# A hybrid block on one core: Mamba's input weights split inside the first expert stage, a ring of three experts, loops written out, no GpSimd drain

### Which function is being tuned?

```python
x = x + attention(layernorm(x), w_qkv, w_out)          # 16 heads, window 128
x = x + ffn(layernorm(x), gate_w, w1, w2)              # 8 experts, top 2, inner 352, SiLU gate
x = x + mamba(layernorm(x), in_proj_w, conv_w, ...)    # in_proj 512 -> 2320 columns
x = x + ffn(layernorm(x), gate_w, w1, w2)              # the same experts

def ffn(h, gate_w, w1, w2):
    topw, sel = top_k(softmax(h @ gate_w.T), 2); topw /= topw.sum(-1)
    g, u = split(h @ w1[e].T); out = sum_e combine[:, e] * ((silu(g) * u) @ w2[e].T)

def mamba(x, in_proj_w, ...):
    z, xBC, dt = split(x @ in_proj_w.T)                # 1024, 1280, 16 columns
    xBC = silu(causal_conv4(xBC)); y = ssd_scan(...) + D * x_ssm
    y = y * silu(z); return (y / rms(y) * norm_w) @ out_proj_w.T
```

### What was edited?

Five things change. The ring holds three experts instead of four, and the arithmetic that finds a slot's place in it goes from a bit mask to two comparisons. The freed SBUF holds the high half of Mamba's input weights; the rest half is written over the raw weights. The load of the raw weights is cut into 16 DMAs and follows the third expert's load; in slots 18 to 25 of moe_a ScalarE and VectorE split one eighth of the columns (1160 elements per partition) at the end of a slot, and the nine splits in Mamba with their waits are gone. Mamba's turns, and the slots on ScalarE and VectorE, are written out instead of looped. The blocks of the slots, in moe_a and in moe_b, are closed without GpSimd's queue drain.

```diff
@@ -48,7 +48,7 @@
 WE = W1E + W2E
-RING, CHUNK = 4, (W1E + W2E) // 8
+RING, CHUNK = 3, (W1E + W2E) // 8
...
@@ -163,6 +164,9 @@
         self.w_in_raw = rounded(self, "w_in_raw", self.w_in_at, KD, WIN_COLS, dt=F32)
+        self.w_high_at = self.w_in_at - KD * WIN_COLS
+        self.w_in_parts = (rounded(self, "w_in_high", self.w_high_at, KD, WIN_COLS),
+                           rounded(self, "w_in_rest", self.w_in_at, KD, WIN_COLS))
         self.wqkv, self.att_work_at = cut(self.arena, self.att_at, KD, 3 * D)
...
@@ -1023,8 +1028,11 @@
-            link(nc.vector.tensor_copy(owner, owner_f))
-            link(nc.vector.tensor_scalar(place_in_ring, owner, RING - 1, None, ALU.bitwise_and))
+            link(nc.vector.tensor_scalar(turn_f, owner_f, float(RING), -float(RING), ALU.is_ge, ALU.mult))
+            link(nc.vector.tensor_scalar(again_f, owner_f, float(2 * RING), -float(RING), ALU.is_ge, ALU.mult))
+            link(nc.vector.tensor_tensor(turn_f, turn_f, again_f, ALU.add))
+            link(nc.vector.tensor_tensor(turn_f, turn_f, owner_f, ALU.add))
+            link(nc.vector.tensor_copy(place_in_ring, turn_f))
...
@@ -1073,7 +1081,7 @@
     from_rows, to_rows = from_rows.bitcast(U32), to_rows.bitcast(U32)
-    assert at <= core.w_in_at
+    assert at <= core.w_high_at, at - core.w_high_at
     picked, placed = sem("index_read"), sem("index_to")
...
@@ -1082,20 +1090,23 @@
     assert SLOTS % 2
-    gate_made, mixer_in = sem("gate_made"), sem("mixer_in")
-    with nc.Block() as block:
+    gate_made, mixer_in, mixer_high, mixer_rest = sem("gate_made"), sem("mixer_in"), sem("mixer_high"), sem("mixer_rest")
+    mixer_parts = [slice(j * (WIN_COLS // 8), (j + 1) * (WIN_COLS // 8)) for j in range(8)]
+    mixer_slots = {18 + j: j for j in range(8)} if in_w is not None else {}
+    with nc.Block(no_gpsimd_drain=True) as block:
         @block.sync
...
                 if e == RING and in_w is not None:
-                    sp.dma_start(core.w_in_raw, in_w).then_inc(mixer_in, 16)
+                    for k in range(KD):
+                        for first in range(0, WIN_COLS, WIN_PART):
+                            part = slice(first, first + WIN_PART)
+                            sp.dma_start(core.w_in_raw[:, k, part], in_w[:, k, part]).then_inc(mixer_in, 16)
                 if e >= RING:
...
                 load_expert(core, sp, w_split, e, weights_in)
-            if in_w is not None:
-                sp.wait_ge(mixer_in, 16)
             sp.wait_ge(weights_in, 16 * EXPERTS)
...
@@ -1158,26 +1169,23 @@
-            def step(s, par):
-                act_out(s, par)
-                gated(s + 1, 1 - par)
-                turned(s + 2, par)
-                result(s, par)
+            def mixer_split(j):
+                act.wait_ge(mixer_in, 16 * 4 * KD)
+                c = mixer_parts[j]
+                nc.scalar.activation(core.w_in_parts[0][:, :, c], core.w_in_raw[:, :, c], ACT.Copy).then_inc(mixer_high, 1)
...
-            for par in range(2):
-                step(par, par)
-            with act.Fori(1, loops) as i:
-                for par in range(2):
-                    step(2 * i + par, par)
-            step(last - 2, 0)
-            act_out(last - 1, 1)
-            gated(last, 0)
-            result(last - 1, 1)
-            act_out(last, 0)
-            result(last, 0)
+            for s in range(SLOTS):
+                act_out(s, s % 2)
+                if s < last:
+                    gated(s + 1, 1 - s % 2)
+                if s < last - 1:
+                    turned(s + 2, s % 2)
+                result(s, s % 2)
+                if s in mixer_slots:
+                    mixer_split(mixer_slots[s])
...
@@ -1199,24 +1207,24 @@
-            def step(s, par):
-                rest_of_act(s, par)
-                product(s + 1, 1 - par)
-                rest_of_rows(s + 2, par)
+            def mixer_split(j):
+                dve.wait_ge(mixer_high, j + 1)
+                c = mixer_parts[j]
+                nc.vector.tensor_tensor(core.w_in_parts[1][:, :, c], core.w_in_raw[:, :, c], core.w_in_parts[0][:, :, c],
+                                        ALU.subtract).then_inc(mixer_rest, 1)
...
             product(0, 0)
-            for par in range(2):
-                step(par, par)
-            with dve.Fori(1, loops) as i:
-                for par in range(2):
-                    step(2 * i + par, par)
-            step(last - 2, 0)
-            rest_of_act(last - 1, 1)
-            product(last, 0)
-            rest_of_act(last, 0)
+            for s in range(SLOTS):
+                rest_of_act(s, s % 2)
+                if s < last:
+                    product(s + 1, 1 - s % 2)
+                if s < last - 1:
+                    rest_of_rows(s + 2, s % 2)
+                if s in mixer_slots:
+                    mixer_split(mixer_slots[s])
...
@@ -1360,18 +1366,15 @@
     dtT, at = cut(arena, at, PAIR)
+    zs, at = cut(arena, at, 2, INNER)
+    decays, at = cut(arena, at, H, BLK)
+    xs, at = cut(arena, at, INNER)
+    xskip, at = cut(arena, at, INNER)
+    xdt, at = cut(arena, at, INNER)
+    xlast, at = cut(arena, at, INNER)
+    y, at = cut(arena, at, INNER)
+    xo, at = cut(arena, at, D)
     scored_at = at
-    late = core.w_in_at
-    zs, late = cut(arena, late, 2, INNER)
-    decays, late = cut(arena, late, H, BLK)
-    xs, late = cut(arena, late, INNER)
-    xskip, late = cut(arena, late, INNER)
-    xdt, late = cut(arena, late, INNER)
-    xlast, late = cut(arena, late, INNER)
-    y, late = cut(arena, late, INNER)
-    xo, late = cut(arena, late, D)
-    assert late <= core.left
     small = bank[2]
...
@@ -1421,13 +1421,10 @@
-        def turns(eng, one_turn):
-            one_turn(0, 0)
-            with eng.Fori(0, (TURNS - 2) // 2) as j:
-                one_turn(2 * j + 1, 1)
-                one_turn(2 * j + 2, 0)
-            one_turn(LAST, 1)
+        def turns(one_turn):
+            for i in range(TURNS):
+                one_turn(i, i % 2)
...
@@ -1472,7 +1469,7 @@
             turn(0, first=True)
-            with sp.Fori(1, TURNS - 2) as i:
+            for i in range(1, TURNS - 2):
                 turn(i)
...
@@ -1606,7 +1597,7 @@
-                return core.keep[:, bass.ds(i % TURNS_PER_BATCH, 1)]
+                return core.keep[:, i % TURNS_PER_BATCH:i % TURNS_PER_BATCH + 1]
...
@@ -1779,26 +1765,14 @@
             dve.wait_ge(a_ready, 2)
+            convolve(link, 0, 0)
             magnitudes(link, 0)
-            split(5)
+            convolve(link, 0, 1)
             time_steps(link, 0, 0)
-            convolve(link, 0, 0)
-            split(6)
-            convolve(link, 0, 1)
-            split(7)
-            convolve(link, 0, 2)
-            split(8)
-            convolve(link, 0, 3)
-            convolve(link, 0, 4)
-            dve.wait_ge(w_rest, len(columns))
-            turn(link, 0, 0, first=True)
-            with dve.Fori(0, (TURNS - 2) // 2) as j:
-                link = Chain(dve, chains[1], j, 70)
-                turn(link, 2 * j + 1, 1)
-                turn(link, 2 * j + 2, 0)
-                link.end()
-            link = Chain(dve, chains[2])
-            turn(link, LAST, 1, front=False)
+            for unit in range(2, UNITS):
+                convolve(link, 0, unit)
+            for i in range(TURNS):
+                turn(link, i, i % 2, first=(i == 0), front=(i < LAST))
             mean_of(TILES - 1)
...
@@ -1961,31 +1931,24 @@
-            for b in range(UNITS):
-                split(b)
             act.wait_ge(rows_here, 96)
...
             turned_steps_out(0)
+            conv_in(0, 1)
             e_mags(0)
-            split(5)
-            conv_in(0, 1)
-            split(6)
             conv_out(0, 0, 0)
             conv_in(0, 2)
-            split(7)
             conv_out(0, 1, 0)
             conv_in(0, 3)
-            split(8)
             conv_out(0, 2, 0)
...
             conv_out(0, 4, 0)
-            act.wait_ge(w_rest, len(columns))
             gate(0, 0)
-            turns(act, turn)
+            turns(turn)
             turned_out(TILES - 1)
...
@@ -2193,20 +2156,17 @@
                 turn_rows(par, par)
-            pe.wait_ge(w_rest, 1)
             channels(0, 0)
...
             for unit in range(1, UNITS):
-                pe.wait_ge(w_rest, unit + 1)
                 channels(0, unit)
...
                     steps_by_row(0)
-            pe.wait_ge(w_rest, len(columns))
             gate_rows(0, 0, 0, cin_ready, 4)
...
             pe.wait_ge(mag_ready, 1)
-            turns(pe, turn)
+            turns(turn)
             turn_y(TILES - 1)
```

More of the change, by code:

```diff
@@ L58 @@
 WIN_COLS = 2 * INNER + 2 * STATE + MHEADS
+WIN_PART = WIN_COLS // 4
 class Chain:
@@ L956, in sort_rows @@
     owner_f, at = cut(arena, at, SLOTS)
-    owner, at = cut(arena, at, SLOTS)
-    owner = owner.bitcast(I32)
+    turn_f, at = cut(arena, at, SLOTS)
+    again_f, at = cut(arena, at, SLOTS)
+    assert 2 * RING < EXPERTS <= 3 * RING
```

(25 more changed lines are left out.)

### Where does the old version spend its time?

The page is one execution under the profiler, slowest core; times in us unless marked ns, Lnnn a source line. Parts: engine busy times, 40 slices in busy tenths (PEclk is TensorE's granted clock), DMA queues, the critical chain, the costliest instruction groups (busy, mean ns, idle before and its releaser), DMA issues. The chain is left out here.

```text
span 1756.5 us, 35608 instructions
## 1 busy us (share of the span) xinstructions
PE 1524.9 (87%) x11778; PEld 1248.2 (71%) x11794; DVE 901.2 (51%) x2062; ACT 716.4 (41%) x1777; POOL 635.8 (36%) x625
## 2 busy tenths in 40 slices
PE   3999999997497999955999989998999857999996
PEld 3787778876396889945767667666776447888995
DVE  3677677774521222217677675875867552222221
ACT  2666666664031222224544454543455202222221
POOL 5556555653032435422232222322223202343542
PEclk9999999998698999987999999998999968999998
DMA  5255445544489785432000101001000136987543
GB/s 199 96 189 195 147 165 187 198 152 150 150 268 343 203 246 93 77 49 71 13 31 19 49 20 32 31 20 38 31 19 19 38 114 219 302 238 211 91 79 43
DMA packets 92316, 212.38 MB, mean 121 GB/s; under 512 B 6944, under 2 KB 6944, under 8 KB 90656
## 3 DMA queue, kind: packets, MB, share of 16 engines
q1 hardware_dynamic: 74576, 166.58, 27.0%
q0 software_dynamic: 17472, 40.90, 12.0%
q10 hardware_dynamic: 144, 3.15, 0.5%
HBM read 136.94 MB, written 73.66 MB: 120 GB/s over the span
## 5 line engine op out<-in xcount | busy, mean ns | idle before, releaser
L1243 PE MATMUL bank<-ring,halves 128*128 x1872 | 336.2, 329 | 7.0 <-DVE halves L1199 7.0
L1243 PEld LDWEIGHTS bank<-ring,halves 128*128 128x128 f32 x1872 | 306.9, 191 | 14.7 <-issue 8.2
L493 POOL TENSOR_TENSOR arena<-arena 128x1024 f32<-128x1024 f32 x64 | 123.8, 1934 | 146.3 <-DVE arena L569 144.6
L1624 DVE SCALAR_TENSOR_TENSOR arena<-arena 128x256 f32<-128x256 f32 x240 | 139.8, 625 | 13.1 <-ACT arena L1840 10.3
L1154 ACT ACTIVATE arena<-bank 128x512 f32<-128x512 f32 x78 | 46.7, 598 | 234.6 <-DMA mid_rows<-arena 83.9
L1509 POOL TENSOR_TENSOR arena<-arena 128x1024 f32<-128x1024 f32 x16 | 31.5, 1968 | 274.5 <-ACT arena L1891 247.1
L689 ACT ACTIVATE arena<-arena 128x256 f32<-128x256 f32 x256 | 126.4, 499 | 1.1 <-DVE arena L561 1.1
L768 PE MATMUL bank<-arena 128*128 128x128 f32 x1024 | 124.4, 281 | 1.7 <-ACT arena L670 0.8
L768 PEld LDWEIGHTS bank<-arena 128*128 128x128 f32 x1024 | 118.4, 194 | 7.6 <-issue 2.6
L2097 PE MATMUL bank<-arena 128*128 128x512 f32 x256 | 116.3, 608 | 1.2 <-ACT arena L1884 1.2
L1144 ACT ACTIVATE halves<-bank 128x512 fp32r<-128x512 f32 x78 | 46.6, 597 | 162.4 <-PE bank L1228 162.4
(11 more groups left out here) (261 smaller groups left out, 3288.6 us busy)
## 6 DMA issues: line engine op xcount, KB each, us to landing
ring<-expert_halves SPq DMA_DIRECT2D x16, 4352.0 KB, 18.4
expert_halves<-expert_high SPq DMA_DIRECT2D x16, 1088.0 KB, 8.5
expert_halves<-expert_rest SPq DMA_DIRECT2D x16, 1088.0 KB, 10.9
arena<-in_w_dram SPq DMA_DIRECT2D x8, 1088.0 KB, 7.0
normalised_rows<-arena SPq DMA_DIRECT2D x33, 256.0 KB, 2.0
arena<-in_x_dram SPq DMA_DIRECT2D x32, 256.0 KB, 2.8
arena<-mid_rows SPq DMA_DIRECT2D x32, 256.0 KB, 2.7
w_in_raw<-in_in_w_dram SPq DMA_DIRECT2D x1, 4640.0 KB, 16.4
```

The lines of the kernel that those rows point to most:

```text
L493: nc.gpsimd.tensor_tensor(held, held, spread(rinv[:, HG * g:HG * g + HG], 2, 2 * P), ALU.mult)\
L1243: last = nc.tensor.matmul(bank[1 + 2 * par + part][:, 0:INTER], rows_parts[a][:, par, k * P:k * P + P], weights(at, b, (2 * k + part) * IN ...
L1624: last = nc.vector.scalar_tensor_tensor(out=slot[:, j], in0=cin[:, c, k:k + PAIR], scalar=taps[:, c, k:k + 1], in1=slot[:, j], op0=ALU.mul ...
```

### What were the times without the change?

| | us |
|---|---|
| median of 3 runs | 1755.57 (1754.47 to 1755.64) |
| profiled execution, its own time | 1758.76 |
| its span in the trace | 1756.5 |
| TensorE busy | 1524.9 (87%) |
| VectorE / ScalarE / GpSimd busy | 901.2 / 716.4 / 635.8 |

### Faster or slower?

The edit saved 3.0% of the run time.

The kernel takes 1702.0 us (1700.3 to 1704.3) against 1755.3 us before: a ratio of 0.970, 95% interval 0.969 to 0.971. The profiled executions span 1756.5 and 1702.6 us.

What follows compares the result with a forecast made beforehand. TensorE was taken to bound the expert stages and Mamba's turns, so only its idle times count: 6 us at block ends, 12 at Mamba's start, 8 for turns, 26 less a little, 24, giving 1731 us, between 1714 and 1748.

Steps and rivals of the forecast that it cites:

- 3 us at each of two block ends for GpSimd's drain: Seam from first expert stage to Mamba, and kernel's end: leaving out GpSimd's drain gains 3 us each, 6 us in all.
- Mamba's start at 12 us: Start of Mamba, nine splits gone: 2 us of TensorE's first wait, 6 of the second, 4 from VectorE's shorter chain.
- That the splits cost nothing in the slots: Eight slots: moved splits add about 2.3 us each on engines that idle longer than that, so they cost nothing.
- 8 us for the loop's back edge in Mamba: Mamba's turns written out: TensorE's waits for issue, 5.8 and 4.0 us, each twice, look like the back edge; gain 8 us.
- no more than 0: Ring of three experts: it loads later but still one expert ahead, so its gain is no more than 0.
- gaps that would reappear elsewhere: Whole kernel: the 26 us sum of gains is cut to 24 us for gaps reappearing elsewhere.
- The fear on the other side: Mamba's eight turns: straight code stalls 4.9 us at each, 39 us against 10, ending near 1769 us; slower: 0.06.

### Why the forecast had the direction right and the size wrong

The main cause of the measured gain is no single part of the change: five parts each gave some microseconds, all by shortening times in which TensorE stood still, was fed late or ran slowly behind a pause. One part after another was taken out of the changed kernel, or, for the ring, put alone into the kernel before. By the stretches that this lengthened or shortened in the traces, leaving out GpSimd's drain is worth about 13 us, the written-out Mamba turns 12, the splits moved out of Mamba 9 and the cut of the weight load 4 to 7; the ring of three is worth 8 by its whole time. They sum to 46 to 49 us of the 53. By the whole times of the same runs, each set against the kernel before that was measured beside it, the five are 15, 15, 13, 6 and 8 us, 57 in all. Either way a part is known to a few microseconds only: the second stage's slots alone took 279.3 to 286.1 us in kernels alike there.

The forecast took 3 us at each of two block ends for GpSimd's drain, an estimate, out of 6.8 us left over behind the landing of the last add. That step failed: the drain was nearly all of the 6.8 us. With the drain put back alone, the pause at the seam went from 4.0 to 10.5 us and the tail of the kernel from 8.7 to 15.2 us, 6.5 us each; the time rose to 1718.2 us. The mechanism was right, the term half its size. No estimate was needed, since the trace of the kernel before has the drain as an instruction of GpSimd's sequencer, listed under the line of the slot block (duration in ns, start in us):

```profile
L1086 POOLq DRAIN  x1: 6432/6432/6432, 780.9 to 780.9; - x1
```

The last add had landed at 780.7 us, so taking the landing off was right. Barriers and the clearing of semaphores, with which the forecast shared the rest, have the 0.8 us from the drain's end to Mamba's first instruction at 788.1 us.

It took Mamba's start at 12 us: 2 for a shorter wait on the normalised rows, 6 for one on the convolution's input and 4 for VectorE's shorter chain. The trace shows 10.7 us, in much the same parts: counted from Mamba's first instruction the first wait fell by 2.3 us, the second by 5.0, the rest is 3.4. With the splits back in Mamba in their old order the start was 9.1 us longer. This step held; the new order of the first steps, which the forecast did not weigh, gave nothing (with the old order alone the start took 2.0 us more and the turns 2.6 less). That the splits cost nothing in the slots nearly held: the first stage's slots take 283.8 us without them and 283.2 to 286.4 us with them, but in the slots with splits TensorE waits once or twice for VectorE, 0.9 to 2.9 us in all.

It took 8 us for the loop's back edge in Mamba, out of TensorE's waits for issue, 9.8 us in all. The trace shows 14.2 us, and with the turns looped again they took 11.9 us more. The mechanism was right and the size too small, because only the waits were counted. Behind the back edge that was looked at, TensorE ran at a granted clock of 0.54 for 9.4 us (at the same place without loops the clock falls too, but to a mean of 0.82), and each back edge lengthened the turn ahead of it and the one behind it, by 3.1 to 3.6 us each in the looped run; of the 11.9 us, 8.8 were waits for issue, and the other 3 went with the slower clock. The page "Runtime: NRT & Kernel Launch" of the Trainium skill (section "Instruction fetch mechanics") says that a taken branch out of the instruction window has to fetch its target before execution goes on. The trace agrees with waits of up to 3.2 us at the first products behind the branch; that it is the fetch that fills them, no run here shows.

It gave the ring of three "no more than 0", since it still loads one expert ahead. That step failed: it asked only whether an expert's weights would come in time, and they do: in neither trace does TensorE wait for one. The ring alone, in the kernel before, gave 7.9 us (ratio 0.9955, 0.9938 to 0.9972). In its trace the first stage's slots went from 295.6 to 290.4 us, and TensorE's waits for gathered rows inside them from 15.6 to 9.8 us. Most of that is one wait, beside the load of Mamba's weights, of 6.6 us where it was 10.9 us. Why the ring shortens it stays open: this load then runs beside the fourth expert's, 18 us earlier, and no longer beside the fifth's. Where the other 3 us of the 7.9 come from stays open too; the second stage's slots went from 285.9 to 282.3 us, but with waits for gathered rows of 6.1 and 5.8 us and within the scatter.

That the load of Mamba's weights was cut in 16 was not weighed at all. In one piece, and all else as changed, it brings the slots of the first stage from 283.2 to 286.4 us up to 290.3 us, with one wait of 8.1 us for gathered rows. Before the change a gather issued behind that 4.6 MB transfer and an expert's 4.4 MB landed after 16.1 us, and TensorE waited 10.9 us. The 9.2 us that these slots gained in all come from such waits: they fell from 15.6 to 4.1 us, and without them the slots take 280.0 us before and 282.3 us after, the difference being about the waits for VectorE that the splits brought in. Why a large transfer delays the gathers (the size of its packets, or the amount queued) was not tried apart.

The forecast also took 2 us off its sum for gaps that would reappear elsewhere; the stretches show none but the 0.9 to 2.9 us of waits for VectorE.

The fear on the other side, that straight code stalls at every turn as the loop did at two, did not come: turns two to seven all take 71.7 us.

### What carries over to other kernels?

When a block end shows a pause, look first for the sequencers' own instructions in it: the drain stood there with its length. Where the trace does not divide a pause, bound a gain by the whole of it, not by a share. Behind a loop edge look at the clock too: the pause there cost more than its own length. When a load is sized or moved, ask which small transfers run beside it and who waits for those, since weights that come early can still make the rows come late. A buffer ring deeper than the work needs is not always free; here one expert less was worth about 8 us of 1755.

### What did the runs show of the hardware?

VectorE and GpSimd hold each other up at Mamba's start. In the changed kernel the first convolution there meets GpSimd's scaling of the output weights; the timeline after, 785 to 815 us:

```profile
786.82 8.00 POOL L1534 TENSOR_TENSOR arena<-arena 128x1024 f32<-128x1024 f32 x4 [9.44 <-DMA arena<-in_out_w_dram]
...
787.51 8.51 DVE L1615 SCALAR_TENSOR_TENSOR arena<-arena 128x256 f32<-128x256 f32 x6 [6.85 <-ACT arena L1810]
...
796.26 2.71 DVE L1615 SCALAR_TENSOR_TENSOR arena<-arena 128x256 f32<-128x256 f32 x6
```

Six operations of one form take 8.51 us while GpSimd works and 2.71 us after it: the four that meet it take 1.5 to 2.1 us each, the others 0.5 us. GpSimd's operations beside them take 2.07 us instead of 1.89. With the old order of the first steps, small operations met it instead, and two of about 0.2 us took 1.4 and 1.5 us. The page "SBUF — State Buffer" of the Trainium skill (section "Who interferes with whom") says that a VectorE operation with two SBUF inputs contends with a GpSimd operation that reads SBUF, since its second input comes through a read interface that the two share, and that the shared ports are locked and not divided. The trace agrees, with 5.8 us lost by six operations.

The drain's cost was not expected: 6.43 us for one instruction of GpSimd's sequencer, after the last add had landed, at the end of a block that has issued 78 indirect DMAs. At the ends of the attention and the Mamba block, which issue none, GpSimd's drain takes 0.65 and 0.66 us in the same trace. Whether its length follows the number of indirect DMAs was not tried.
